# Second-layer tails and weight spreads of an attention kernel, from 32x128 matmul tiles to 32x64 tiles

## The edit

The two second-layer banks and two spread banks become four banks, one for each pair: columns 0 to 199 hold its second layer, columns 200 to 399 its spread weights. The second-layer heads are 8 matmuls of 200 columns instead of 4 of 400. Tails and spreads are split by side: 8 + 8 matmuls on 32x64 tiles instead of 4 + 4 on 32x128, all in one stage after the second-layer heads. ScalarE evicts pairs 0 and 1 while VectorE pools pairs 2 and 3, then they change over, each waiting for the other. VectorE evicts side 1 of the first-layer heads in every octet (before, ScalarE took both sides in every second octet from the seventh on). The softmax steps move by up to one step, and the last octets' spreads go to other banks. The same values are computed.

```diff
--- before.py
+++ after.py
 LAST_MIXED = LAST + 1 - SHARE_LAG
         tail_ps = psum("tail_ps", [128, 512])
-        h2_ps = psum("h2_ps", [128, 2, 512])
-        share_ps = psum("share_ps", [128, 2, 512])
+        pair_ps = psum("pair_ps", [128, PAIRS, 512])
         out_ps = psum("out_ps", [128, 512])
...
@@ -132,32 +133,24 @@
 
 
 
-        def logits_at(step):
-            return [k for k in range(GROUPS) if step == MOST * (k + 1) + 1]
-
-        def softmax_at(step):
+
+        def masked_at(step):
             return [k for k in range(GROUPS) if step == MOST * (k + 1) + 2]
 
-
-        def act_has_both(g):
-            return g % 2 == 1 and g > SHARE_LAG
-
-        def dve_heads(count):
-            return sum(not act_has_both(g) for g in range(count))
-
-
-        def layer2_banks(g):
-            return head_ps if g == LAST else h2_ps
-
-
-
-        def shared(g):
-            if g <= LAST_MIXED + 1:
-                banks = share_ps if g <= LAST_MIXED else h2_ps
-                return [banks[:, p // 2, T * (p % 2):T * (p % 2 + 1)] for p in range(PAIRS)]
-            if g == LAST - 1:
-                return [bank[:, 0:T] for bank in (h2_ps[:, 0], h2_ps[:, 1], tail_ps, out_ps)]
-            return [bank[:, 0:T] for bank in (share_ps[:, 0], share_ps[:, 1], head_ps[:, 0], head_ps[:, 1])]
+        def normalised_at(step):
+            return [k for k in range(GROUPS) if step == MOST * (k + 1) + 3]
+
+        def shared_by(step):
+            return max(0, min(step, LAST + 1) - SHARE_LAG + 1)
+
+        def shared(g, p):
+            if g <= LAST_MIXED:
+                return pair_ps[:, p, SHARED_AT:SHARED_AT + T]
+            if g <= LAST_MIXED + 2:
+                at = T * (g - LAST_MIXED - 1)
+                return pair_ps[:, p, at:at + T]
+            at = T * (g - LAST_MIXED - 3)
+            return (head_ps[:, 0], head_ps[:, 1], tail_ps, out_ps)[p][:, at:at + T]
 
         block = ctx.enter_context(nc.Block())
 
...
@@ -275,30 +268,28 @@
 
             def layer2_heads(g):
                 pe.wait_ge(h1_act, g + 1)
-                pe.wait_ge(h1_dve, dve_heads(g + 1))
-                if g < LAST:
-                    wait(pe, h2_ready, 2 * g)
+                pe.wait_ge(h1_dve, g + 1)
+                wait(pe, h2_ready, 2 * g)
+                wait(pe, pool_ready, shared_by(g))
                 if g == 0:
                     pe.wait_ge(rest_in, 16)
                     pe.wait_ge(bias_ready, 2)
+                for col in range(2):
+                    for s in range(SIDES):
+                        for r in range(2):
+                            half = slice(HALF * r, HALF * (r + 1))
+                            nc.tensor.matmul(
+                                pair_ps[HALF * s:HALF * (s + 1), 2 * r + col, 0:T], w2_head[half],
+                                h1[half, g % H1_SLOTS, s, col], start=True, stop=True, skip_group_check=True)
+
+            def layer2_tails(g):
+                pe.wait_ge(tail_ready, g + 1)
                 for s in range(SIDES):
-                    for r in range(2):
-                        half = slice(HALF * r, HALF * (r + 1))
-                        nc.tensor.matmul(
-                            layer2_banks(g)[HALF * s:HALF * (s + 1), r, 0:2 * T], w2_head[half],
-                            h1[half, g % H1_SLOTS, s], start=True, stop=True, skip_group_check=True)
-
-            def layer2_tails(g, col):
-                pe.wait_ge(tail_ready, g + 1)
-                if col == 1:
-                    pe.wait_ge(h2_done, 2 * g + 1)
-                    pe.wait_ge(h2_ready, 2 * g + 1)
-                for r in range(2):
-                    p = 2 * r + col
-                    rows = slice(QUAD * p, QUAD * (p + 1))
-                    last = nc.tensor.matmul(layer2_banks(g)[:, r, T * col:T * (col + 1)], w2_tail[rows],
-                                            tails[rows, g % TAIL_SLOTS], start=False, stop=True,
-                                            skip_group_check=True)
+                    for p in range(PAIRS):
+                        rows, half = slice(QUAD * p, QUAD * (p + 1)), slice(HALF * s, HALF * (s + 1))
+                        last = nc.tensor.matmul(pair_ps[half, p, 0:T], w2_tail[rows, half],
+                                                tails[rows, g % TAIL_SLOTS], start=False, stop=True,
+                                                skip_group_check=True)
                 last.then_inc(h2_done, 1)
 
             def layer3(g):
@@ -312,26 +303,20 @@
                         start=o == 0, stop=o == MOST - 1)
                 last.then_inc(logit_done, 1)
 
-            def share_out(g, pairs):
+            def share_out(g):
                 k, o = g // MOST, g % MOST
                 if g == 0:
                     pe.wait_ge(share_ready, 1)
-                if k < GROUPS - 2:
+                if k < GROUPS - 1:
                     pe.wait_ge(prob_ready, k + 1)
                 else:
-                    pe.wait_ge(prob_act, k - GROUPS + 3)
-                wait(pe, pool_ready, g if g <= LAST_MIXED else g - 1)
-                if g == LAST_MIXED + 1:
-                    pe.wait_ge(h2_ready, 2 * LAST)
-                if g == LAST_MIXED + 2:
-                    pe.wait_ge(h2_ready, 2 * LAST + 2)
-                if 0 in pairs and g <= LAST_MIXED + 1:
-                    pe.wait_ge(share_done, 2 * g + 1)
-                for p in pairs:
-                    rows = slice(QUAD * p, QUAD * (p + 1))
-                    last = nc.tensor.matmul(shared(g)[p], share[rows, o].rearrange("j s e -> j (s e)"),
-                                            prob[rows, k % 2], start=True, stop=True)
-                last.then_inc(share_done, len(pairs) // 2)
+                    pe.wait_ge(prob_act, 1)
+                for s in range(SIDES):
+                    for p in range(PAIRS):
+                        rows, half = slice(QUAD * p, QUAD * (p + 1)), slice(HALF * s, HALF * (s + 1))
+                        last = nc.tensor.matmul(shared(g, p)[half], share[rows, o, s], prob[rows, k % 2],
+                                                start=True, stop=True, skip_group_check=True)
+                last.then_inc(share_done, 1)
 
             biases()
             for step in range(OCTETS + 1):
@@ -339,22 +324,19 @@
                     layer1_heads(step)
                 if step >= 1:
                     layer2_heads(step - 1)
-                    layer2_tails(step - 1, 0)
+                    layer2_tails(step - 1)
                 if step >= SHARE_LAG:
-                    share_out(step - SHARE_LAG, (1, 3))
+                    share_out(step - SHARE_LAG)
                 if step >= 2:
                     layer3(step - 2)
                 if step < OCTETS:
                     layer1_tails(step)
-                if step >= 1:
-                    layer2_tails(step - 1, 1)
-                if step >= SHARE_LAG:
-                    share_out(step - SHARE_LAG, (0, 2))
-            share_out(LAST_MIXED + 1, (1, 3))
             layer3(LAST)
-            share_out(LAST_MIXED + 1, (0, 2))
-            for g in range(LAST_MIXED + 2, OCTETS):
-                share_out(g, range(PAIRS))
+            pe.wait_ge(pool_ready, LAST_MIXED + 1)
+            share_out(LAST_MIXED + 1)
+            share_out(LAST_MIXED + 2)
+            share_out(LAST_MIXED + 3)
+            share_out(LAST_MIXED + 4)
 
         @block.scalar
         def _(act):
...
-            def layer2_out(g, col):
-                act.wait_ge(h2_done, 2 * g + 1 + col)
-                wait(act, logit_done, g - H2_SLOTS + 1)
-                pairs = h2[:, g % H2_SLOTS].rearrange("p (r c) t -> p r c t", r=2)
-                nc.scalar.activation(pairs[:, :, col], layer2_banks(g)[:, :, T * col:T * (col + 1)],
+            def layer2_out(g, r):
+                if r == 0:
+                    act.wait_ge(h2_done, g + 1)
+                    wait(act, share_done, shared_by(g + 1))
+                    wait(act, logit_done, g - H2_SLOTS + 1)
+                else:
+                    wait(act, pool_half, shared_by(g + 1))
+                nc.scalar.activation(h2[:, g % H2_SLOTS, 2 * r:2 * r + 2], pair_ps[:, 2 * r:2 * r + 2, 0:T],
                                      ACT.Relu, bias=b2_col).then_inc(h2_ready, 1)
 
...
             for step in range(OCTETS):
                 if step >= 2:
+                    layer2_out(step - 2, 0)
                     layer2_out(step - 2, 1)
-                for k in softmax_at(step):
+                if step >= 1:
+                    tails_out(step - 1)
+                heads(step)
+                for k in masked_at(step):
                     exponentials(k)
-                heads(step)
-                if step >= 1:
-                    layer2_out(step - 1, 0)
-                tails_out(step)
+            layer2_out(LAST - 1, 0)
             layer2_out(LAST - 1, 1)
+            tails_out(LAST)
             exponentials(GROUPS - 2)
             layer2_out(LAST, 0)
```

(60 more changed lines are left out.)

## The computation

```python
# per core: query (256, 64), keys (256, 200, 64), seq_len (256,)
din = concat([q, keys, q - keys, q * keys], -1)      # 256 features
h = relu(din @ W1 + b1)                               # 80 units
h = relu(h @ W2 + b2)                                 # 40 units
logits = h @ W3 + b3                                  # 1 per key
p = softmax(where(arange(200) < seq_len, logits, -2**32 + 1))
out = concat([p @ keys, query], -1)
```

## Where the time went without the edit

| what | before |
|---|---|
| time, median of 3 runs | 137.54 us (137.2 to 137.72) |
| profiled execution's own time | 136.99 us |
| its span, slowest core (3) | 135.2 us; all cores 133.9 to 135.2 |
| PE busy | 126.3 us (93%), 1814 matmul instructions |
| PEld busy | 66.0 us (49%), 1814 weight loads |
| DVE busy | 74.1 us (55%) |
| ACT busy | 91.9 us (68%) |
| POOL busy | 70.1 us (52%) |
| granted TensorE clock, mean of core 3 | 0.980 |

### One profiled run, no edit

The page is one execution under the profiler, slowest core; times in us unless marked ns, Lnnn a source line. Parts: engine busy times, 40 slices in busy tenths (PEclk is TensorE's granted clock), DMA queues, the critical chain, the costliest instruction groups (busy, mean ns, idle before and its releaser), DMA issues.

```text
span 135.2 us, 4860 instructions; the slowest of 8 cores (133.9 to 135.2 us)
## 1 busy us (share of the span) xinstructions
PE 126.3 (93%) x1814; PEld 66.0 (49%) x1814; DVE 74.1 (55%) x383; ACT 91.9 (68%) x224; POOL 70.1 (52%) x82
## 2 busy tenths in 40 slices
PE   5969999999999999999999999999999999999750
PEld 2234545555555555555555555455555554554430
DVE  1622225284755656565738384665655564836784
ACT  4044667677868687778787777868687777877320
POOL 0099999999856574747485856657472000000000
PEclk9999999999999999999999999999999999999975
DMA  3989842334344434443333433444440000000000
GB/s 94 238 270 307 291 140 67 109 121 117 112 121 128 121 126 121 119 123 114 109 94 84 123 115 114 121 126 121 128 141 5 0 0 22 5 0 0 0 7 5
DMA packets 5495, 14.06 MB, mean 104 GB/s; under 512 B 992, under 2 KB 1248, under 8 KB 5472
## 3 DMA queue, kind: packets, MB, share of 16 engines
q1 hardware_dynamic: 5472, 13.75, 34.6%
HBM read 13.61 MB, written 0.13 MB: 102 GB/s over the span
## 4 chain that ended last, share of the span: by engine, by line
PE 86%; DMA 5%; DVE 4%; issue 1%; SPq 1%; ACT 1%; DVEq 0%
PE h_ps L299 23%; PE head_ps L261 19%; PE h_ps L287 17%; PE out_ps L310 11%; PE tail_ps L271 8%; PE share_ps L332 6%; DMA c<-rest 5%; DVE product L477 3%; PE head_ps L299 1%; PE h_ps L332 1%; SPq L167 1%; PE head_ps L287 1%; DVE h L445 1%; ACT h L384 0%; ACT prob L397 0%
## 5 line engine op out<-in xcount | busy, mean ns | idle before, releaser
L477 DVE CUSTOM_DVE_ANT_0 product<-share_ps,keys 128x200 f32<-128x200 f32 x116 | 35.6, 362 | 21.0 <-PE share_ps L332 21.0
L384 ACT ACTIVATE h<-h_ps,w 128x400 f32<-128x400 f32 x62 | 37.2, 600 | 13.3 <-PE h_ps L299 9.8
L199 POOL TENSOR_TENSOR w_own<-w_scaled,w_key 128x384 f32<-128x384 f32 x30 | 30.0, 1001 | 24.7 <-PE tail_ps L271 23.7
L299 PE MATMUL h_ps<-tails,c 32*128 32x200 f32 x248 | 37.7, 376 | 0.4 <-ACT h L384 0.3
L369 ACT ACTIVATE h<-head_ps,head_bias 128x200 f32<-128x200 f32 x90 | 32.2, 428 | 8.0 <-PE head_ps L261 8.0
L332 PE MATMUL share_ps<-prob,share 32*128 32x200 f32 x232 | 35.6, 379 | 0.0
L299 PEld LDWEIGHTS h_ps<-tails,c 32*128 32x128 f32 x248 | 19.4, 183 | 30.2 <-issue 30.2
L261 PE MATMUL head_ps<-keys,w_own 64*64 64x200 f32 x512 | 29.0, 342 | 1.3 <-DVE h L445 1.3
L194 POOL TENSOR_TENSOR w_scaled<-w 128x384 f32<-128x384 f32 x30 | 24.9, 829 | 7.2 <-DVE w_own L433 6.0
L287 PE MATMUL h_ps<-h,c 64*64 64x400 f32 x248 | 27.8, 514 | 0.0
L261 PEld LDWEIGHTS head_ps<-keys,w_own 64*64 64x64 f32 x512 | 16.5, 132 | 9.9 <-issue 8.8
(11 more groups left out here) (46 smaller groups left out, 57.6 us busy)
## 6 DMA issues: line engine op xcount, KB each, us to landing
keys<-keys_t SPq DMA_DIRECT2D x32, 400.0 KB, 3.3
w<-first SPq DMA_DIRECT2D x1, 257.5 KB, 3.3
c<-rest SPq DMA_DIRECT2D x1, 230.0 KB, 7.0
query_out<-w SPq DMA_DIRECT2D x1, 64.0 KB, 3.1
pooled_out<-pooled SPq DMA_DIRECT2D x1, 48.0 KB, 1.6
len_i<-lengths SPq DMA_DIRECT2D x1, 8.0 KB, 7.5
pooled_out<-pooled SPq DMA_DIRECT2D x1, 16.0 KB, 1.4
```

The costliest lines, as they stand in the source:

```text
L199: nc.gpsimd.tensor_tensor(w_own[:, g % OWN_SLOTS], w_scaled[:], w_key[:, None, :].broadcast_to(shape), ALU.add).then_inc(own_step, 1)
L299: last = nc.tensor.matmul(layer2_banks(g)[:, r, T * col:T * (col + 1)], w2_tail[rows], tails[rows, g % TAIL_SLOTS], start=False, stop=True ...
L384: nc.scalar.activation(pairs[:, :, col], layer2_banks(g)[:, :, T * col:T * (col + 1)], ACT.Relu, bias=b2_col).then_inc(h2_ready, 1)
L477: last = nc.vector.tensor_tensor_reduce(out=product[:, g % 2, p], in0=shared(g)[p], in1=keys[:, g, p], scale=1.0, scalar=0.0, op0=ALU.mult ...
```

## Expected

TensorE was taken to set the time; -0.43 + 0.12 + 0.10 = -0.21 us a step, times 27 about -5.5 us, gave 132.3 us, with a range of 128.0 to 139.5.

## Timing with the edit

The edit saved 5.9% of the run time.

The changed kernel takes 129.18 us (median of 4 runs, 128.44 to 130.19) against 137.37 us of the kernel before (4 runs beside it): ratio 0.9406, 95% interval 0.9334 to 0.9479, so 8.2 us less. A median here is over all runs of a kernel, while a ratio to the kernel before compares fast runs only and leaves out the slow ones, in which some cores show a lower granted clock. The profiled execution took 130.19 us; its slowest core (3) has a span of 128.3 us, 6.9 us less than before.

The account below looks back on a forecast made before the run.

Parts of the forecast that it names:

- TensorE as the limit, never idle: Middle of the kernel, 56 to 122 us: TensorE sets the time and is never idle at a granted clock of 1.00.
- The mixed stage: Tails and spreads in each step: 32 instructions at 0.026 us take about 0.85 us instead of 1.28, so 0.43 us go.
- The second-layer heads: Second-layer heads in each step: sixteen instructions like the first layer's take 0.84 instead of 0.72 us, plus 0.12.
- mostly hidden: Wait for ScalarE and VectorE on the pair banks: 1.55 us against 1.66 us of other TensorE work; 0.1 us a step.
- what is added: Costs added to each step: 0.12 us for longer second-layer heads and 0.10 us for delays of the change-over.
- The sum: Whole kernel: -0.21 us a step, times 27 steps with both tails and spreads, gives about -5.5 us.
- Start and end stay about as they are: Start and end of the kernel, with softmax and the last poolings: about unchanged in time.
- The feared other side: Mixed stage: 32 instructions at 0.052 us take 1.7 us, each step gains 0.6, about 153 us; any slowdown over 0.5%: 0.19.

## Review

### Why the prediction was right in its direction and short in its size

The main cause of the 8.2 us: the tails and the spreads (the two small jobs on 32-row tiles) run in one mixed stage of TensorE per step instead of two. With the single stage but the old tiles of 32x128 the kernel took 128.23 us; with the new tiles of 32x64 but the two stages its ratio to the kernel before was 1.0022 (0.9965 to 1.0079). The new tiles by themselves made a step 0.02 to 0.04 us shorter and the time no shorter. The single stage takes 0.75 us out of a step without spreads, and out of a step with spreads 0.41 us, about half of which the kernel gives back in a new wait: on core 3, 3.57 us of the gain lie before the first spread and 3.80 in the 26 steps behind it. The merging came together with new banks and with side 1 of the first-layer heads moved to VectorE in every octet; these weren't made apart, but the old steps in which ScalarE took both sides last 3.65 us and the others 3.61, so that move can be worth only a few hundredths of a microsecond in a step.

Why one stage is cheaper: both forms stream the same columns, 0.34 us for the tails and 0.34 for the spreads. The rest is overhead of the stages: 0.55 - 0.34 = 0.21 us and 0.73 - 0.34 = 0.39 us before, 0.87 - 0.68 = 0.19 us after. So 0.41 us went, in two parts.

- About 0.2 us, by an estimate from these rows, is the entry into one more stage of another tile shape. Entering the 32-row stage takes 0.19 to 0.21 us more than its columns in these traces; two changes of other shapes, added to a variant with a shortened change-over, cost 0.14 and 0.16 us (3.20 to 3.49 us a step, 123.84 to 130.96 us).
- About 0.18 us more lay in the second old stage alone. That stage had to wait for ScalarE's eviction of the first half: its loads start 0.11 to 0.12 us behind the end of that eviction in every step of all eight cores, and its first spread comes 0.12 to 0.13 us behind its first tail (63.88 and 64.01 us), where the first stage, which waited for nothing, has 0.02 us. With one stage this wait and its half step are gone. What the wait costs was read from the trace and not tested on its own.

Point by point:

- TensorE as the limit, never idle: right only in part. Apart from the pauses told below, its matmuls show as busy in the middle of both traces at a granted clock of 1.00, but in both kernels it waits for other engines in every step. Before, the second-layer heads and the second mixed stage each stood 0.11 us behind an eviction of ScalarE; after, the second-layer heads stand 0.22 us behind ScalarE's second one.
- The mixed stage, forecast at 0.85 us in place of 1.28: right in size, 0.87 us. The reason given for it, a short pitch of the weight loads on small tiles, was wrong: with half as many loads of twice the width the stage takes 0.89 us. The loads never set its length.
- The second-layer heads, forecast 0.12 us longer because of sixteen instructions instead of eight: wrong. Freed of most of their waiting they take 0.68 us, where the eight instructions took 0.72, or 0.67 in the first octet, which had no eviction to wait for.
- The change-over of ScalarE and VectorE on the pair banks, forecast as "mostly hidden", 0.1 us a step: mis-sized. The estimate compared 1.55 us of change-over with 1.66 us of TensorE's other work, but TensorE loads the next weights well before that work's last matmul ends: 0.56 us behind the first loads of the first-layer heads in steps without spreads, and with them only after 0.88 us. The wait is 0.23 us in every step with spreads: with a quarter of the columns in the second half of the change-over the kernel went from 129.25 to 123.84 us. The profile doesn't list it as idle time of TensorE. "PSUM Bottleneck" in the Trainium skill's page "TensorEngine Tiling (Array Packing)" warns that the copy out of PSUM may become the bottleneck after a 4x speedup of TensorE by tiling. Here the evictions cost those 0.23 us of waiting without such a speedup, as the tiles brought none.
- The two errors in what is added cancelled each other, by luck: +0.12 + 0.10 us were forecast, and +0.19 measured, which is 0.04 less of work and old waiting, and 0.23 more of new waiting. So the step came out near the forecast, 3.65 to 3.42 us, -0.23 for -0.21.
- The sum: 27 times 0.21 us is 5.7 us, written as 5.5, and the time forecast is 5.2 below the 137.54 us of before. That is a small part of the 3.0 us by which it fell short.
- "Start and end stay about as they are": this is the step that failed. The steps before the first spread also had two tail stages, and they were put at nothing. They fell from 3.61 to 2.86 us: one stage of 0.52 us for 0.54 + 0.58, and second-layer heads of 0.68 us for 0.84, since they no longer wait for the eviction of the second half (in the kernel before it ended at 17.91 us and their loads began at 18.02). VectorE's first eviction also no longer stands behind a load of constants that landed at 9.15 us, and the second first-layer heads start at 9.53 us instead of 10.14. By the sixth heads that makes 3.57 us on core 3, and 2.8 to 3.9 us on the eight cores: about the whole gap between the forecast gain of 5.2 us and the 8.2 measured. The end lost 0.2 to 1.3 us.
- The feared other side, 32 small instructions at 0.052 us each and 153 us: did not happen; sixteen 32x64 loads pass in 0.23 us.

### What to carry to other kernels

Count the changes of tile shape in a step of TensorE, and group stages of one shape: in this kernel each change costs about 0.15 to 0.2 us, while narrower tiles of the same rows brought nothing when the row groups were already full. Read steps of every kind (start-up, steady state, drain) before multiplying a saving by a number of steps. And where TensorE is "never idle", look at its weight loads: a constant distance between the end of another engine's instruction and the next loads, step after step (0.11 us here behind ScalarE), is a wait that hides behind matmuls in flight.

### What the runs showed of the hardware beyond this

- A change of the array's tile shape between stages of TensorE costs 0.14 to 0.16 us (measured by adding two), with gaps of 0.29 to 0.32 us between the weight loads at each change in that run.
- Weight loads that wait for a single eviction of ScalarE start 0.11 us behind its end, in the kernel before on all eight cores.
- TensorE paused on single cores, with no engine's event at the end: on core 3 of the changed kernel the steps that ended at 41.4, 45.7 and 53.6 us took 3.65, 4.26 and 4.59 us instead of 3.42. They are why that core's last 26 steps took 90.96 us and not 26 x 3.42 = 88.9. The pauses fall on the same steps of several cores: the step of 3.65 us is the eleventh on six of the eight. The single-stage kernel with 32x128 tiles, 5290 instructions and 16 packets on the instruction queue, had no step above 3.48 us on any core from the eighth on; the changed kernel has 6314 instructions and 20 packets. But the kernel with two more changes of tile shape, 6315 instructions and 20 packets, had steps of 3.49 us and only one above 3.50 there (3.58 us). Whether the fetching of instructions is the cause wasn't tested.
